# The chunk loop of a selective scan on eight cores: TensorE's work in pairs of chunks, log decays spread in pairs, VectorE's decays left in PSUM

## The chip, the cores and the metric

One Trainium2 chip, eight cores. Each core takes two of the sixteen images and shares nothing with the others. The metric is the device time of the slowest core in microseconds. Engines are named as in the profile: PE is TensorE (PEld its weight loads), DVE VectorE, ACT ScalarE, POOL GpSimd, SP the queue that issues DMAs.

## The reference

Two residual layers on x of 16 x 64 x 64 x 96. Layer 0 is a group norm, an up-sampling, two products with a quadratic between them, and a low-pass. Layer 1, where the change is, is a group norm, a projection to 192 channels, a 3x3 depthwise convolution with SiLU, and a selective scan of the image in four directions (rows and columns, forward and backward), with 6 heads of 32 channels and a state of 16 for each:

```
decay = exp(dt * As);  xu = dt[..., None] * us
h = dec[:, :, None, None] * h + xu_t[..., None] * b_t[:, :, None, :]
y = einsum('bkdn,bkn->bkd', h, c_t)          # for each of the 4096 tokens in turn
ys + us * Dsr, merged over the directions, layer norm, @ w_out
```

## The kernel before

Each core works through its two images, and each image through two scan orders `o`: order 0 takes the image's rows as chunks, order 1 its columns, so that a chunk of Q=64 tokens is strided in memory. Both directions of an order are done together, one on partitions 0 to 63, the other on 64 to 127. An order has NC=64 chunks and three phases between meetings of all engines: preparation (B and C of all chunks, softplus, sums of logs), the chunk loop, and the carry of states between chunks. The change touches the chunk loop, which so runs four times (image 0 order 0, image 0 order 1, image 1 order 0, image 1 order 1: loops 1 to 4 below), and one step of the preparation (`a_in_halves`).

The chunk loop is software-pipelined by hand. `skewed([(k, op), ...])` calls at each tick t every op for chunk t+k, in that order, on its engine; each engine runs its own list in order, and they meet through semaphores. For chunk c:
- ACT `copy_u_twice` (L1063) copies the chunk's u into `ud`; PE `turn_u` (L810) transposes it into bank c%2 (two matmuls); DVE `scale_u` (L1510) multiplies it out of PSUM by dt into `up`.
- DVE `spread_a` (L1501) writes the log decays, split into two fp16 halves `a16`, times a triangle `tri16` into `r16`, 2 x 384 elements a chunk, in a ring of two chunks; PE `log_decay` (L827) sums them with two fp16 matmuls into bank 2+c%2; ACT `decay` (L1136) takes the exponential into `ee`, 128x384 fp32 in SBUF; `weigh_g` (L384) multiplies it by the masked C.B product `gm` into `mk`: on DVE for even chunks, on POOL for odd ones (`on_pool`, SHARE is 2 for both orders).
- POOL `weigh_b` (L1234 in the loop) makes the weighted B of the chunk, 128x96, up to eight chunks ahead (BRING).
- PE `add_state` (L848), called at odd chunks, sums the states of two chunks into banks 4 and 5 (48 small matmuls); ACT `state_in` (L1128, two instructions) empties them.
- PE `inner` (L862, twelve matmuls in the trace) multiplies `up` by `mk` into banks 6 and 7. Every fourth chunk ACT `keep_inner` (L1143, order 0) or DVE `add_inner` (L1527, order 1, over columns) takes the bank.

PE's list is `skewed([(0, turn_u_later), (0, log_decay), (-2, add_state), (-3, inner)])`, DVE's `[(1, spread_a), (0, scale_u), (-1, weigh_g_main), (-5, add_inner)]`, ACT's `[(2, copy_u_later), (0, decay), (-3, state_in), (-5, keep_inner)]`, POOL's `[(0, weigh_b), (-1, weigh_g_share)]`. The last of ACT's list says that the two banks of a pair of chunks are emptied right behind the exponential three chunks on. `add_state` waits for the pair before it with

```
pe.wait_ge(dh_read, n0 // 2 + p)
```

A decay bank is free for the next chunk when ACT has read it (`reuse(pe, e_ready, n0, c, 2)`).

## Time and profile before

| what | us |
|---|---|
| median of 3 runs (1416.9 to 1422.7) | 1418.7 |
| the profiled execution, its own time | 1422.0 |
| its span on the slowest core (the others 1408.8 to 1414.9) | 1420.2 |
| PE, PEld, DVE, ACT, POOL busy | 1286, 926, 859, 662, 434 |
| the four chunk loops together | 406 |

The profile is that of the slowest core. The busy times are sums over phases with different limits; a matmul's end is modelled, so a busy PE need not be at its peak. For this change the chunk loops are read by themselves, and within them one pair of chunks: who waits for whom, and from which start to which start.

### The profile page before, as it was taken

To read this page: it belongs to the slowest core of one execution; us is meant where nothing else is said; L and a number is where in the kernel's file an instruction comes from. 1 tells how busy PE (TensorE), PEld (TensorE's weight loads), DVE (VectorE), ACT (ScalarE), POOL (GpSimd) and SP (SyncE) were. 2 spreads that over 40 slices of the span, in tenths; PEclk is the share of its full clock that TensorE was granted. 3 is DMA by queue.
4 is the path that set the end of the run, shared out by engine and by line. 5 is a ranking of instruction groups with operands and counts; after the bars stand their busy time and mean duration, and the time that the engine had idled before them with its cause. 6 is when DMAs were issued, how large, how long until landed. Compare 5 with 4: busy or idle time off the path is not lost.

```text
span 1420.2 us, 45873 instructions; the slowest of 8 cores (1408.8 to 1420.2 us)
## 1 busy us (share of the span) xinstructions
PE 1286.2 (91%) x19976; PEld 926.3 (65%) x19976; DVE 858.5 (60%) x1338; ACT 662.3 (47%) x1506; POOL 433.9 (31%) x665
## 2 busy tenths in 40 slices
PE   4999999988989988879989999999898999888897
PEld 4977873455557954547988778534555588545587
DVE  2522247959872269994553122598699523999664
ACT  2344314446664446664333443145466544566451
POOL 7000000006664116565220000000276640456650
PEclk9999999999999999999979999999999999999998
DMA  5000000001000010010010000000100000100001
GB/s 85 2 1 1 1 1 0 1 2 26 4 4 2 3 24 3 4 38 12 13 34 2 1 1 1 0 0 1 25 4 4 3 3 2 25 4 4 3 3 46
DMA packets 25734, 13.86 MB, mean 10 GB/s; under 512 B 24704, under 2 KB 25280, under 8 KB 25408
## 3 DMA queue, kind: packets, MB, share of 16 engines
q1 hardware_dynamic: 24336, 10.62, 3.7%
q8 instruction: 161, 2.64, 0.8%
q10 hardware_dynamic: 1200, 0.30, 0.2%
q14 instruction: 37, 0.30, 0.1%
HBM read 4.57 MB, written 3.15 MB: 5 GB/s over the span
## 4 chain that ended last, share of the span: by engine, by line
PE 72%; DVE 18%; issue 5%; ACT 2%; DMA 1%; DVEq 1%; ACTq 0%; SPq 0%; PEldq 0%
PE bank L919 9%; PE bank L668 7%; PE bank L656 7%; PE bank L902 5%; DVE r L1501 4%; PE bank L716 4%; PE bank L862 4%; PE bank L827 4%; DVE arena L1406 4%; PE bank L744 3%; PE bank L758 3%; PE bank L636 3%; PE bank L848 3%; DVE arena L1527 3%; PE bank L810 3%
## 5 line engine op out<-in xcount | busy, mean ns | idle before, releaser
L1234 POOL TENSOR_TENSOR arena<-wsuf,arena 128x96 f32<-128x96 f32 x256 | 123.4, 500 | 398.5 <-DVEq L345 398.5
L1501 DVE TENSOR_TENSOR r<-a,tri 128x768 f16<-128x768 f16 x256 | 225.1, 880 | 0.8 <-PE bank L827 0.7
L384 POOL TENSOR_TENSOR arena<-arena 128x384 f32<-128x384 f32 x128 | 149.0, 1164 | 131.6 <-ACT arena L1136 119.3
L1136 ACT ACTIVATE arena<-bank 128x384 f32<-128x384 f32 x256 | 125.7, 491 | 130.3 <-PE bank L827 129.5
L827 PE MATMUL bank<-r,after 128*128 128x384 f16 x512 | 130.5, 338 | 37.5 <-DVE r L1501 36.1
L1234 POOL TENSOR_TENSOR arena<-ecum,arena 128x96 f32<-128x96 f32 x256 | 118.2, 493 | 105.6 <-PE bank L902 93.7
L1063 ACT ACTIVATE arena<-arena 96x256 f32<-96x256 f32 x256 | 135.6, 531 | 2.7 <-DVEq L345 2.7
L1550 DVE TENSOR_TENSOR arena<-arena,bank 96x512 f32<-96x512 f32 x64 | 63.9, 998 | 120.3 <-PE bank L919 120.0
L1385 DVE COPY arena<-bank 96x384 f32<-96x384 f32 x48 | 39.3, 818 | 157.4 <-PE bank L668 157.4
L1015 ACT ACTIVATE arena<-bank,bias 128x384 f32<-128x384 f32 x144 | 83.3, 581 | 107.5 <-PE bank L656 104.3
L1406 DVE SCALAR_TENSOR_TENSOR arena<-arena,wconv 96x1024 f32<-96x1024 f32 x88 | 112.2, 1280 | 26.4 <-ACT arena L1041 23.9
L919 PE MATMUL bank<-arena 32*32 32x128 f32 x3072 | 125.2, 271 | 0.0
L1167 ACT ACTIVATE arena<-bank 96x512 f32<-96x512 f32 x128 | 72.7, 587 | 103.0 <-PE bank L902 103.0
L919 PEld LDWEIGHTS bank<-arena 32*32 32x32 f32 x3072 | 110.6, 131 | 10.9 <-issue 10.9
L668 PEld LDWEIGHTS bank<-w2s,arena 128*96 128x96 f32 x1152 | 105.2, 165 | 13.4 <-issue 7.3
L862 PE MATMUL bank<-arena 128*32 128x64 f32 x3072 | 108.5, 225 | 3.0 <-issue 3.0
L656 PE MATMUL bank<-arena,w1s 96*128 96x384 f32 x288 | 103.6, 498 | 4.3 <-DVEq L345 3.4
L716 PE MATMUL bank<-arena,diag 128*96 128x512 f32 x224 | 103.8, 610 | 4.0 <-ACT arena L1035 4.0
L668 PE MATMUL bank<-w2s,arena 128*96 128x96 f32 x1152 | 105.4, 248 | 0.0
L810 PE MATMUL bank<-cst,arena 96*128 96x96 f32 x512 | 99.1, 277 | 5.8 <-DVEq L345 4.8
L848 PEld LDWEIGHTS bank<-arena 64*32 64x32 f32 x6144 | 66.3, 107 | 52.1 <-DVE arena L1510 29.6
L862 PEld LDWEIGHTS bank<-arena 128*32 128x32 f32 x3072 | 67.6, 109 | 47.8 <-issue 37.3
(166 smaller groups left out, 2065.4 us busy)
## 6 DMA issues: line engine op xcount, KB each, us to landing
arena<-dec SPq DMA_DIRECT2D x4, 780.0 KB, 6.8
arena<-in_x SPq DMA_DIRECT2D x2, 1536.0 KB, 12.7
out<-arena SPq DMA_DIRECT2D x8, 384.0 KB, 3.1
cst<-in_consts SPq DMA_DIRECT2D x1, 483.0 KB, 6.2
wbc<-in_wbc SPq DMA_DIRECT2D x1, 192.0 KB, 5.8
arena<-in_W2T ACTq DMA_DIRECT2D x1, 144.0 KB, 7.9
arena<-in_W ACTq DMA_DIRECT2D x1, 144.0 KB, 14.2
w1t<-in_W1T SPq DMA_DIRECT2D x1, 144.0 KB, 14.5
```

The lines of the kernel that those rows point to most:

```text
L384: return eng.tensor_tensor(mk[:, c % WRING].rearrange("p (r t) -> p r t", r=R), ee[:, c % WRING].rearrange("p (r t) -> p r t", r=R), gm3[: ...
L656: mm(bank[3 * (t % 2) + k][:, 0:NROW * GRID], w1s[0:C, 128 * k:128 * k + 128], xu3[:, NROW * t:NROW * (t + 1), :], start=True, stop=True). ...
L668: i = mm(o, sq[:, t % 2, k, h * GRID:(h + 1) * GRID], w2s[:, k, :], start=(k == 0), stop=(k == KH - 1))
L716: i = mm(bank[4 + j % 4][0:C, :], diag[:, first + t, :], xp4p[:, g, 8 * r + t // 3:8 * (r + 1) + t // 3, t % 3:t % 3 + W], start=(t == 0), ...
L810: i = nc.tensor.transpose(bank[c % 2][:, g * C:(g + 1) * C], ud[0:C, c % 4, g].rearrange("p k t -> p (k t)"), ident(C))
L827: i = mm(bank[2 + c % 2][:, 0:R * Q], after16[:, :], part, start=(k == 0), stop=(k == 1))
L862: i = mm(y_bank(q)[32 * r:32 * r + 32, g, k, :], up[:, c % 4, h * DH:(h + 1) * DH], mk[:, c % WRING, h * Q:(h + 1) * Q], start=True, stop= ...
L919: i = mm(y_bank(q)[rows, :, 2 * h + k, :], entering(r, d, 2 * p + k), ch[rows, p % 4, k, :, d, :], start=(d == 0), stop=(d == 1), skip_gro ...
L1063: ac(ud[0:C, c % 4], chunk(u4, o, c).unsqueeze(2).broadcast_to((C, HALF, 2, Q)), ACT.Copy).then_inc(uc_ready, 1)
L1234: return tt(own_rows(c), rc(weight)[:, c, :].rearrange("p (g r) -> p g r", g=HALF).unsqueeze(3).broadcast_to((128, HALF, RH, N)), tok3[:, ...
L1406: i = v.scalar_tensor_tensor(dst, src, wconv[0:C, g, t:t + 1], dst, ALU.mult, ALU.add)
L1501: v.tensor_tensor(r16[:, c % 2].rearrange("p k (t r) -> p k t r", r=R), a16[:, :, R * c:R * c + R].unsqueeze(2).broadcast_to((128, 2, Q, R ...
```

## The change

- PE's list is written out by pairs: two chunks' turns and decays, then the state sums of the pair before, then two inner products (chunks 2p-3 and 2p-2).
- `spread_a` makes two chunks in one instruction, two chunks ahead instead of one; `a16` is laid out by chunk for it, and `r16` moves into the arena with two pairs (four chunks).
- For the even chunks, which DVE weighs, ACT writes the exponential back into its PSUM bank, and DVE reads it there; the bank is free when DVE has weighed it. For the odd ones it still goes to `ee` in SBUF, now a ring of two.

```diff
@@ -143,8 +143,7 @@
         dt = sb("dt", NC * R)
         aa = sb("aa", NC * R)
 
-        a16 = sb("a16", 2 * NC * R, F16)[:, :].rearrange("p (k n) -> p k n", k=2)
-        r16 = sb("r16", 2 * 2 * Q * R, F16)[:, :].rearrange("p (s k n) -> p s k n", s=2, k=2)
+        a16 = sb("a16", 2 * NC * R, F16)[:, :].rearrange("p (c k r) -> p c k r", k=2, r=R)
         rstds = sb("rstds", 4 * NBLK)[:, :].rearrange("p (i n) -> p i n", i=4)
         wsuf = sb("wsuf", NC * R)
         ecum = sb("ecum", NC * R)
@@ -152,7 +151,7 @@
         dec = sb("dec", 2 * SLOT)
 
         xT = sb("xT", L)
-        ARENA = 40660
+        ARENA = 40872
 
         arena = sb("arena", ARENA)
 
@@ -205,9 +204,10 @@
         ud = take(4 * HALF * 2 * Q, ring_at0).rearrange("p (s g k t) -> p s g k t", s=4, g=HALF, k=2)
         up = take(4 * R * DH).rearrange("p (s n) -> p s n", s=4)
         ring_at = at[0]
-        ee = take(WRING * R * Q).rearrange("p (s n) -> p s n", s=WRING)
+        ee = take(WRING // 2 * R * Q).rearrange("p (s n) -> p s n", s=WRING // 2)
         mk = take(WRING * R * Q).rearrange("p (s n) -> p s n", s=WRING)
 
+        r16 = take(2 * 4 * Q * R // 2).bitcast(F16).rearrange("p (s k n) -> p s k n", s=2, k=4)
         decf = take(NST)
 
         ch = take(4 * 4 * HALF * Q, ring_at0).rearrange("p (s k g d t) -> p s k g d t", s=4, k=2, g=HALF, d=2)
@@ -380,8 +380,8 @@
         def on_pool(o, c):
             return c % SHARE[o] == SHARE[o] - 1
 
-        def weigh_g(eng, c):
-            return eng.tensor_tensor(mk[:, c % WRING].rearrange("p (r t) -> p r t", r=R), ee[:, c % WRING].rearrange("p (r t) -> p r t", r=R),
+        def weigh_g(eng, c, decays):
+            return eng.tensor_tensor(mk[:, c % WRING].rearrange("p (r t) -> p r t", r=R), decays,
                                      gm3[:, c, :].unsqueeze(1).broadcast_to((128, R, Q)), ALU.mult)
 
         def weighed(eng, img, o, c):
@@ -820,10 +820,14 @@
 
                     def log_decay(c):
 
-                        pe.wait_ge(r_ready, n0 + (c + 1))
-                        reuse(pe, e_ready, n0, c, 2)
-
-                        for k, part in enumerate((r16[:, c % 2, 0, :], r16[:, c % 2, 1, :])):
+                        pe.wait_ge(r_ready, n0 // 2 + (c // 2 + 1))
+                        if c >= 2:
+                            if on_pool(o, c - 2):
+                                pe.wait_ge(e_ready, n0 + (c - 1))
+                            else:
+                                weighed(pe, img, o, c - 2)
+
+                        for k, part in enumerate((r16[:, c // 2 % 2, c % 2 * 2, :], r16[:, c // 2 % 2, c % 2 * 2 + 1, :])):
                             i = mm(bank[2 + c % 2][:, 0:R * Q], after16[:, :], part, start=(k == 0), stop=(k == 1))
                         i.then_inc(d_ready, 1)
 
@@ -863,7 +867,16 @@
                                    mk[:, c % WRING, h * Q:(h + 1) * Q], start=True, stop=True, skip_group_check=True)
                         i.then_inc(inner_ready, 1)
 
-                    skewed([(0, turn_u_later), (0, log_decay), (-2, add_state), (-3, inner)])
+                    for p in range(NP + 2):
+                        for c in (2 * p, 2 * p + 1):
+                            if c < NC:
+                                turn_u_later(c)
+                                log_decay(c)
+                        if 0 < p <= NP:
+                            add_state(2 * p - 1)
+                        for c in (2 * p - 3, 2 * p - 2):
+                            if 0 <= c < NC:
+                                inner(c)
                     ph.end()
 
 
@@ -1131,9 +1144,13 @@
 
                     def decay(c):
                         act.wait_ge(d_ready, n0 + (c + 1))
-                        if c >= WRING:
-                            weighed(act, img, o, c - WRING)
-                        ac(ee[:, c % WRING, :].rearrange("p (r t) -> p r t", r=R), bank[2 + c % 2][:, 0:R * Q].rearrange("p (t r) -> p r t", r=R), ACT.Exp).then_inc(e_ready, 1)
+                        d = bank[2 + c % 2][:, 0:R * Q]
+                        if on_pool(o, c):
+                            if c >= WRING:
+                                weighed(act, img, o, c - WRING)
+                            ac(ee[:, c // 2 % (WRING // 2), :].rearrange("p (r t) -> p r t", r=R), d.rearrange("p (t r) -> p r t", r=R), ACT.Exp).then_inc(e_ready, 1)
+                        else:
+                            ac(d, d, ACT.Exp).then_inc(e_ready, 1)
 
                     def keep_inner(c):
 
@@ -1241,7 +1258,7 @@
 
                         pool.wait_ge(e_ready, n0 + (c + 1))
                         reuse(pool, inner_ready, n0, c, WRING)
-                        weigh_g(nc.gpsimd, c).then_inc(m_pool, 1)
+                        weigh_g(nc.gpsimd, c, ee[:, c // 2 % (WRING // 2)].rearrange("p (r t) -> p r t", r=R)).then_inc(m_pool, 1)
 
 
                     def weigh_b(c):
@@ -1469,8 +1486,8 @@
 
 
                         own(v.tensor_scalar(aclip[:, :], aa[:, :], -1000.0, None, ALU.max))
-                        own(v.tensor_copy(a16[:, 0, :], aclip[:, :]))
-                        own(v.tensor_tensor(a16[:, 1, :], aclip[:, :], a16[:, 0, :], ALU.subtract))
+                        own(v.tensor_copy(a16[:, :, 0, :], rc(aclip)))
+                        own(v.tensor_tensor(a16[:, :, 1, :], rc(aclip), a16[:, :, 0, :], ALU.subtract))
 
                     SOFTPLUS = {EARLY: log_dt, EARLY + 1: one_plus, EARLY + 2: dt_and_a, EARLY + 3: a_in_halves}
 
@@ -1497,10 +1514,13 @@
                     ph.end()
 
                     def spread_a(c):
-                        reuse(dve, d_ready, n0, c, 2)
-                        v.tensor_tensor(r16[:, c % 2].rearrange("p k (t r) -> p k t r", r=R),
-                                        a16[:, :, R * c:R * c + R].unsqueeze(2).broadcast_to((128, 2, Q, R)),
-                                        tri16[:, :].rearrange("p (t r) -> p t r", r=R).unsqueeze(1).broadcast_to((128, 2, Q, R)),
+
+                        if c % 2:
+                            return
+                        reuse(dve, d_ready, n0, c + 1, 4)
+                        v.tensor_tensor(r16[:, c // 2 % 2].rearrange("p k (t r) -> p k t r", r=R),
+                                        a16[:, c:c + 2].rearrange("p c k r -> p (c k) r").unsqueeze(2).broadcast_to((128, 4, Q, R)),
+                                        tri16[:, :].rearrange("p (t r) -> p t r", r=R).unsqueeze(1).broadcast_to((128, 4, Q, R)),
                                         ALU.mult).then_inc(r_ready, 1)
 
                     def scale_u(c):
@@ -1518,7 +1538,7 @@
 
                         dve.wait_ge(e_ready, n0 + (c + 1))
                         reuse(dve, inner_ready, n0, c, WRING)
-                        weigh_g(v, c).then_inc(m_dve, 1)
+                        weigh_g(v, c, bank[2 + c % 2][:, 0:R * Q].rearrange("p (t r) -> p r t", r=R)).then_inc(m_dve, 1)
 
                     def add_inner(c):
                         q, k = divmod(c, YB)
@@ -1528,7 +1548,7 @@
 
                     v.memset(state(0)[:, :, 0:1], 0.0)
                     v.memset(state(1)[:, :, NC:SLOT], 0.0)
-                    skewed([(1, spread_a), (0, scale_u), (-1, weigh_g_main), (-5, add_inner)])
+                    skewed([(2, spread_a), (0, scale_u), (-1, weigh_g_main), (-5, add_inner)])
                     ph.end()
```

PE, in the middle of the loop, before: a turn (L810), a decay (L827), an inner (L862), and with the second chunk of the pair the state sums (L848) between decay and inner.

```order
L810 MATMUL bank<-cst,arena 128x96 x2
L827 MATMUL bank<-r,after 128x384 x2
L862 MATMUL bank<-arena 32x64 x6
L810 MATMUL bank<-cst,arena 128x96 x2
L827 MATMUL bank<-r,after 128x384 x2
L848 MATMUL bank<-arena 32x32 x24
L862 MATMUL bank<-arena 32x64 x6
```

And with the change, where the decay is L831, the state sums L852 and the inner L866 (the program counts a float32 matmul once, the trace twice):

```order
L810 MATMUL bank<-cst,arena 128x96 x2
L831 MATMUL bank<-arena,after 128x384 x2
L810 MATMUL bank<-cst,arena 128x96 x2
L831 MATMUL bank<-arena,after 128x384 x2
L852 MATMUL bank<-arena 32x32 x24
L866 MATMUL bank<-arena 32x64 x12
```

The first inner of the pair has moved from behind the first decay to behind the state sums, ahead of which the second turn now stands directly behind the first decay.

DVE, at the same place, before: spread (L1501), scale_u (L1510), weigh (L384).

```order
L1501 TENSOR_TENSOR r<-a,tri 128x768
L1510 TENSOR_TENSOR arena<-bank,dt 128x192
L1501 TENSOR_TENSOR r<-a,tri 128x768
L1510 TENSOR_TENSOR arena<-bank,dt 128x192
L384 TENSOR_TENSOR arena<-arena 128x384
```

And with the change, where the spread is L1521 and scale_u L1530:

```order
L1521 TENSOR_TENSOR arena<-a,tri 128x1536
L1530 TENSOR_TENSOR arena<-bank,dt 128x192 x2
L384 TENSOR_TENSOR arena<-bank,arena 128x384
L1521 TENSOR_TENSOR arena<-a,tri 128x1536
L1530 TENSOR_TENSOR arena<-bank,dt 128x192 x2
L384 TENSOR_TENSOR arena<-bank,arena 128x384
```

Two spreads of 768 have become one of 1536, with both scale_u behind it, and the weigh reads a bank.

ACT, at the same place, before: exponential (L1136), state_in (L1128), copy of u (L1063).

```order
L1136 ACTIVATE arena<-bank 128x384
L1128 ACTIVATE arena<-bank 96x32x2 x2
L1063 ACTIVATE arena<-arena 96x256
L1136 ACTIVATE arena<-bank 128x384
L1063 ACTIVATE arena<-arena 96x256
L1136 ACTIVATE arena<-bank 128x384
```

And with the change, where the exponentials are L1151 (to the arena) and L1153 (in its bank), state_in L1141 and the copy L1076:

```order
L1153 ACTIVATE bank<-bank 128x384
L1141 ACTIVATE arena<-bank 96x32x2 x2
L1076 ACTIVATE arena<-arena 96x256
L1151 ACTIVATE arena<-bank 128x384
L1076 ACTIVATE arena<-arena 96x256
L1153 ACTIVATE bank<-bank 128x384
```

Only the target of the exponential ahead of state_in has changed; the order is the same.

## Rows read from the trace of the kernel before

**Rows 1.** Two chunk loops: length, then each engine's busy time (instructions), granted clock

```profile
323.10:419.30 96.20, 86.00 (x2560) 55.20 (x2560) 83.67 (x162) 63.20 (x206) 65.78 (x96) 0.98 0.07 12
524.20:631.20 107.00, 90.39 (x2560) 54.14 (x2560) 106.20 (x178) 71.19 (x190) 66.45 (x96) 0.98 0.05 10
```

**Rows 2.** Decay matmuls L827, loops 1, 2, 3: duration ns min/median/max, first and last start

```profile
L827 PE MATMUL bank<-r,after x128: 322/327/528, 324.0 to 414.4; 128*128 128x384 f16 x128
...
L827 PE MATMUL bank<-r,after x128: 323/327/527, 525.1 to 628.3; 128*128 128x384 f16 x128
...
L827 PE MATMUL bank<-r,after x128: 323/327/528, 1019.4 to 1110.7; 128*128 128x384 f16 x128
```

**Rows 3.** Timeline, order 0: start us, us, engine, line, operation, out<-in, count

```profile
361.50 0.39 PE L810 MATMUL bank<-cst,arena 96*128 96x96 f32 x2
361.73 0.49 PE L827 MATMUL bank<-r,after 128*128 128x384 f16 x2
362.15 0.42 PE L862 MATMUL bank<-arena 128*32 128x64 f32 x12
362.25 0.49 ACT L1136 ACTIVATE arena<-bank 128x384 f32<-128x384 f32 x1 [1.38 <-PE bank L827]
362.50 0.38 PE L810 MATMUL bank<-cst,arena 96*128 96x96 f32 x2
362.64 0.35 ACT L1128 ACTIVATE arena<-bank 96x64 f32<-96x64 f32 x2
362.72 0.49 PE L827 MATMUL bank<-r,after 128*128 128x384 f16 x2
363.14 0.62 PE L848 MATMUL bank<-arena 64*32 64x32 f32 x48
363.69 0.42 PE L862 MATMUL bank<-arena 128*32 128x64 f32 x12
```

**Rows 4.** Timeline, order 0, state sums after an issue gap (in brackets: idle before)

```profile
352.16 0.23 PEld L848 LDWEIGHTS bank<-arena 64*32 64x32 f32 x24 [1.07 <-issue]
...
360.90 0.32 PE L848 MATMUL bank<-arena 64*32 64x32 f32 x17 [0.91 <-issue]
```

**Rows 5.** Waits of loop 2: us in total, times, longest us

```profile
PEld bank L827 <- DVE r L1501: 25.1, 47, 1.1
...
PEld bank L862 <- issue: 9.5, 30, 0.3
```

**Rows 6.** Timeline of DVE, loop 2

```profile
550.68 1.31 DVE L1527 TENSOR_TENSOR arena<-arena,bank 96x512 f32<-96x512 f32 x1
551.90 1.16 DVE L1501 TENSOR_TENSOR r<-a,tri 128x768 f16<-128x768 f16 x1
...
553.25 0.73 DVE L384 TENSOR_TENSOR arena<-arena 128x384 f32<-128x384 f32 x1
...
554.65 0.54 DVE L1501 TENSOR_TENSOR r<-a,tri 128x768 f16<-128x768 f16 x1
555.11 0.34 DVE L1510 TENSOR_TENSOR arena<-bank,dt 128x192 f32<-128x192 f32 x1
555.38 0.54 DVE L384 TENSOR_TENSOR arena<-arena 128x384 f32<-128x384 f32 x1
```

**Rows 7.** Timeline of POOL, the same stretch

```profile
551.64 1.00 POOL L384 TENSOR_TENSOR arena<-arena 128x384 f32<-128x384 f32 x1 [0.64 <-ACT arena L1136]
552.61 0.97 POOL L1234 TENSOR_TENSOR arena<-wsuf,arena 128x96 f32<-128x96 f32 x2
```

**Rows 8.** Line L1510 (scale_u), loop 2: duration ns min/median/max

```profile
L1510 DVE TENSOR_TENSOR arena<-bank,dt x64: 340/343/351, 525.6 to 628.2; 128x192 f32<-128x192 f32 x64
```

**Rows 9.** Line L1489, whole trace: duration ns min/median/max

```profile
L1489 DVE COPY arena<-bank x20: 692/693/694, 291.0 to 1217.2; 64x512 f32<-64x512 f32 x20
```

**Rows 10.** Timeline of PE, last two inner products of loop 2

```profile
630.25 0.65 PE L862 MATMUL bank<-arena 128*32 128x64 f32 x24
```

**Rows 11.** Group of ScalarE's copies of u, loop 2: busy us, mean ns

```profile
L1063 ACT ACTIVATE arena<-arena 96x256 f32<-96x256 f32 x62 | 40.1, 648 | 0.7 <-DVEq L345 0.7
```

## The prediction

> **What bounds the kernel now.** The profiled execution took 1422.0 us, 1420.2 of them the span. The change touches only the chunk loop of each scan order, which runs four times, so I read the table of stretches first: the loops take 96.2, 107.0 and then the same two again, 406 us in all, at a granted clock of 0.98 [rows 1], so the clock is left out of the sum. In order 0 (rows of the image) neither engine is full: PE 86, DVE 84 of 96.2. In order 1 (columns) DVE is busy 106.2 of 107.0. The starts of the first and last decay matmul give the pace, 63 chunks apart: 90.4, 103.2 and 91.3 us [rows 2], the fourth loop again 103.2 (1221.3 to 1324.5). That is 2.87 to 2.90 us a pair of chunks in order 0 and 3.28 in order 1.
>
> Then the timeline, for who sets that pace. With PE free to run [rows 3], a pair is, start to start: turn 0.23 (361.50 to 361.73), decay 0.42 (to 362.15), inner 0.35, turn 0.22, decay 0.42, state sums 0.55 (363.14 to 363.69), and an inner again: 2.55. On top of it come issue gaps of some 0.9 us in the middle of the state sums, ended at 352.16 and 360.90, so every 8.7 us [rows 4]. In order 1 the table of waits has PE's weight loads waiting 25.1 us for the spreads, while its issue waits ahead of the inners are at most 0.3 [rows 5].
>
> DVE's cost is start to start, since one instruction begins some 0.07 us before the row of the last ends [rows 6]: spread 0.47 (554.65 to 555.11), scale_u 0.27, weigh 0.47 (its row of 0.54 less the 0.07), and add_inner of order 1 1.22 every fourth chunk (550.68 to 551.90). Unheld, a pair would take 2 x 0.47 + 2 x 0.27 + 0.47 = 1.95, and 0.61 more in order 1: 2.56. It takes 3.28; the rest is held time. The rows show by whom. The spread at 551.90 lasts 1.16 and ends at 553.06, 0.42 behind the end of POOL's product (551.64 + 1.00); the weigh at 553.25 ends at 553.98, 0.40 behind POOL's pair of small ones (552.61 + 0.97) [rows 6, 7]. 0.40 us is the work itself, so both stood still until the POOL instruction was over. The scale_u, which reads PSUM and one SBUF operand, is never held: 340 to 351 ns over 64 [rows 8].
>
> The Trainium skill ("SBUF — State Buffer", section "SBUF: two separate sides") calls the shared ports an exclusive lock held for the whole instruction, and names a VectorE instruction with two SBUF inputs as one that takes part. By that rule the weigh that reads PSUM leaves the contest; the trace agrees in those rows of scale_u.
>
> **The change, part by part.**
> *Spread in pairs.* 128 instructions of 1536 elements for 256 of 768. Unheld row 0.54, of which 0.40 is work and 0.07 the part that shows start to start; a pair costs 0.80 + 0.07 = 0.87 for 0.94. It can be held once a pair instead of twice. Above, nothing excludes that it is held by a whole POOL product, 1.00 [rows 7]; below, zero.
> *Weigh from PSUM.* The trace has no such read with a step of six elements. Nearest: scale_u, 192 elements from PSUM, 0.34 [rows 8], so 0.14 beyond 0.20 of work; the SBUF weigh, 0.54 with 0.40 of work [rows 6], has the same 0.14. DVE's copy out of PSUM takes 692 to 694 ns, with step 1 in order 0 and with step 8 in order 1 [rows 9]. So I take 0.47 and no holding; the upper bound is each element at twice the time, +0.40 a pair.
> The Trainium skill ("VectorE: DVE Perf Modes", the section on the TRN2 errata) gives VectorE 62 cycles more for a PSUM source, which at 0.96 GHz would be an estimated 65 ns an instruction, 4 us over the 64 of order 1; the two equal remainders above speak against it, and the sum would be 1392 by it.
> *ScalarE's exponential in place.* Read from PSUM and written to SBUF it takes 0.49 [rows 3]. A write to PSUM isn't in the trace; by the rows ScalarE is busy 63 and 71 us of 96 and 107 [rows 1], so 0.1 more or less on each of 32 a loop stays under that cover: nothing. Were the cover gone, 0.1 would be 3 us a loop.
> *The halves of a* are written in runs of six: 0.2 us more at most, four times, nothing.
> *TensorE's order.* Two inners back to back occur at the end of a loop: 24 matmuls, 0.65 from first to last [rows 10], where twelve alone have 0.42 [rows 3]. So the second costs 0.23, not 0.35. Turn straight behind a decay has no row; the two decay matmuls are 0.17 apart, so 0.33 at least and 0.42 at most, the value of today. PE's pair becomes 0.22 + 0.33 + 0.22 + 0.42 + 0.55 + 0.35 + 0.23 = 2.33.
> *The wait that takes this away.* The state sums of pair p need state_in of pair p-2 in their bank emptied, and ScalarE issues that behind the exponential of the even chunk. From the turn's start (361.50): decay +0.23, exponential +0.75 (362.25), state_in +1.14 to +1.49 (362.64 + 0.35) [rows 3]. Today an inner stands ahead of the sums, which start at +1.64 (363.14) and find it done. Now they would be due at 0.22 + 0.33 + 0.22 + 0.42 = +1.20 and wait until about +1.54. Behind PE's wait are both inners and the next turn. PE's pair is 1.54 + 0.55 + 0.35 + 0.23 = 2.67, and I add 0.03 for issue gaps: where PE waits each pair today, in order 1, they have all but gone [rows 5]. So 2.70; with none 2.67, with one of 0.9 kept every 8.7 us 2.95, which would take order 0's gain away.
> *DVE under this order, order 0.* 0.87 + 2 x 0.27 + 0.47 = 1.88 a pair. Its weigh ends near +1.8 (exponential +0.75 to +1.24, then 0.47), before the odd chunk's exponential, which ScalarE starts behind state_in and a copy near +1.75 and ends near +2.24; the spread so starts ahead of POOL's product and is held only by a small one, up to 0.48. 2.36 is under 2.70: PE and ScalarE set the pace. Gain: 181.7 - 63 x 2.70 = 11.6 us over both loops.
> *DVE, order 1.* 1.88 + 0.61 = 2.49 a pair, before holding. ScalarE's copies are strided there (0.65 on average [rows 11]), so the odd exponential ends near +2.47 and POOL's product begins at +2.55. With add_inner in the pair, DVE's weigh ends near +2.66: POOL is first, by 0.11, and the spread waits until its product is done, 0.87 behind the weigh's end. The next weigh so ends 0.87 + 0.87 + 2 x 0.27 + 0.47 = 2.75 behind the first, POOL's next product runs from 2.35 to 3.35 on that scale, and the spread waits 0.61. With add_inner that pair ends at 6.45, when the third product (5.08 to 6.08) is over and only a small one holds, 0.12; the fourth product finds the spread ahead of it, 0. Two pairs take 6.45 and the next two 5.27 by turns, 2.93 a pair. Bounds: never held 2.70 (PE again), held by a whole product each pair 3.49. Gain: 206.4 - 63 x 2.93 = 21.8 us.
> *Start of each loop.* The first decay waits for 1536 elements instead of 768, and the second spread stands ahead of the first scale_u: 0.4 + some 0.1, four times, 2 us.
> Sum: 1422.0 + 2 - 11.6 - 21.8 = 1390.6, 31.4 less. The median of the runs is 1418.7, 3.3 below the profiled one: 1387, said as 1388.
>
> **Rivals.**
> A. *The ports never bite*: the spread gets in ahead of POOL each time, and order 1 runs at PE's 2.70 as well. 2 - 11.6 - (206.4 - 170.1 = 36.3) = -46: 1373. For it: one holding a pair instead of three chances. Against: 0.11 us is the whole margin of POOL over DVE in order 1. Were the state_in wait absent too, 2.60 with issue gaps, 13 less: 1360.
> B. *The PSUM read with a step of six is slow*, +0.40 a pair: order 0 is covered (2.76 against 2.70), order 1 runs at 3.33: +3.4. 2 - 11.6 + 3.4 = -6: 1413. Against it stand the equal copies [rows 9].
> C. *The longer spread is held by a whole product of POOL in every pair* (slower). 2.88 in order 0: -0.3; 3.49 in order 1: 219.9, +13.5. With 2 for the starts, +15: 1434. It decides from about 0.88 us held a pair; today order 1 loses 3.28 - 2.56 = 0.72 a pair in three holdings. For it: the product and the spread are both released by the same exponentials, so their meeting repeats. The same lock rule of the Trainium skill stands behind it. Against: one product a pair is at most met once, and a DVE that is late meets it finished.
> D. *It comes to nothing*: the state_in wait eats PE's gain in order 0, and in order 1 the holding stays 0.72 a pair: 2.87 x 63 = 180.8, 3.21 x 63 = 202.2, so 2 - 0.9 - 4.2 = -3: 1416.
>
> **How the numbers follow.** Forecast 0.55, A 0.20, B 0.10, C 0.08, D 0.07. Below or above 0.5% (7 us, about what a measurement of this kernel can tell from no change) of 1418.7: faster is the forecast, A and a third of B, 0.78; same the rest of B and most of D, 0.13; slower C and a rest, 0.09. The range goes from between A and its extreme, 1366, to B, 1412. The likeliest case's own is 1377 to 1400 (2.75 to 3.1 in order 1).
>
> **What would show it.** Rows of the spread near 0.94 unheld and 1.4 to 1.9 held, 128 of them; DVE's weigh at 0.54 to 0.56 with no tail; 24 matmuls in a row for the inners; PE waiting for state_in of ScalarE some 0.3 us ahead of the state sums; loops of about 91 and 96 us. It is wrong if PE does not wait there, if the weigh grows beyond 0.6, or if the spread's mean in order 1 is over 1.7.

## The result, and the profile after

The changed kernel takes 1459.9 us (median of 4 runs, 1458.6 to 1479.0) against 1420.7 of the kernel before (4 runs, 1416.9 to 1422.8): a ratio of 1.031, 95% interval 1.022 to 1.040. Forecast was 1388. It is slower, by a mechanism that none of the rivals named. The medians given here and below leave out the slow executions, in which the cores of a die show a lower granted clock: one each in experiments 2, 4, 6 and 10, four in experiment 11.

The profiled execution's span is 1458.2 us, 38.0 more than before. The table of stretches for the first two chunk loops comes first, from the first to the last decay, with the columns of [rows 1].

```profile
322.60:429.50 106.90, 78.20 (x2399) 54.34 (x2400) 65.95 (x125) 58.88 (x196) 71.81 (x94) 0.97 0.05 9
538.30:645.40 107.10, 77.98 (x2400) 53.96 (x2400) 82.79 (x139) 66.38 (x182) 71.53 (x94) 0.98 0.04 8
```

The line of the decay matmuls comes second, loops 1 to 4, with the columns of [rows 2].

```profile
L831 PE MATMUL bank<-arena,after x128: 322/323/528, 322.6 to 429.5; 128*128 128x384 f16 x128
...
L831 PE MATMUL bank<-arena,after x128: 322/323/528, 538.3 to 645.4; 128*128 128x384 f16 x128
...
L831 PE MATMUL bank<-arena,after x128: 322/323/528, 1035.5 to 1142.7; 128*128 128x384 f16 x128
...
L831 PE MATMUL bank<-arena,after x128: 322/323/528, 1254.3 to 1361.3; 128*128 128x384 f16 x128
```

The four loops take 106.9, 107.1, 107.2 and 107.0 us where they took 90.4, 103.2, 91.3 and 103.2: 40.1 more together, so all of the loss is here. Two things stand out. The orders no longer differ, though order 1 has 17 us more of VectorE's work (82.8 against 66.0 busy): the pace no longer depends on how much work an engine has. And no engine is near full: PE 78, DVE 66 and 83, POOL 72 of 107. That speaks for a ring of waits: each of several instructions waits for the one before it, and the first for the last.

Then the table of waits of loop 1, with the columns of [rows 5].

```profile
ACT bank L1153 <- PE bank L831: 48.7, 32, 1.8
DVE arena L1530 <- PE bank L866: 42.0, 30, 2.4
...
PE bank L831 <- DVE arena L384: 16.6, 30, 0.7
PE bank L852 <- POOL arena L1251: 10.9, 26, 0.4
```

VectorE's scale_u (L1530) waits 30 times, once a pair, for the inner products (L866), up to 2.4 us. The timeline gives the ring, one turn of it (start us, length, engine, line, operation, idle before):

```profile
582.19 0.49 PE L831 MATMUL bank<-arena,after 128*128 128x384 f16 x2 [0.56 <-DVE arena L384]
...
582.71 0.48 ACT L1153 ACTIVATE bank<-bank 128x384 f32<-128x384 f32 x1 [1.29 <-PE bank L831]
...
583.10 0.34 ACT L1141 ACTIVATE arena<-bank 96x64 f32<-96x64 f32 x2
...
583.58 0.61 PE L852 MATMUL bank<-arena 64*32 64x32 f32 x48 [0.41 <-POOL arena L1251]
...
584.12 0.65 PE L866 MATMUL bank<-arena 128*32 128x64 f32 x24
...
584.68 0.36 DVE L1530 TENSOR_TENSOR arena<-bank,dt 128x192 f32<-128x192 f32 x1 [1.34 <-PE bank L866]
...
584.72 0.99 POOL L384 TENSOR_TENSOR arena<-arena 128x384 f32<-128x384 f32 x1 [1.14 <-PE bank L866]
584.95 0.55 DVE L384 TENSOR_TENSOR arena<-bank,arena 128x384 f32<-128x384 f32 x1
585.41 1.11 DVE L1521 TENSOR_TENSOR arena<-a,tri 128x1536 f16<-128x1536 f16 x1
...
585.64 0.49 PE L831 MATMUL bank<-arena,after 128*128 128x384 f16 x2 [0.56 <-DVE arena L384]
```

From start to start, each number leading up to what it names: the exponential of the even decay 0.52, state_in 0.39, the state sums 0.48, the two inners 0.54, scale_u 0.56, the weigh 0.27, the next even decay 0.69. That is 3.45 a pair; with its first and last pairs a loop averages 3.40. What closes it is this line of `scale_u`, which the change did not touch:

```
reuse(dve, inner_ready, n0, c, 4)      # up has four buffers: wait for inner(c-4)
```

scale_u of chunk 2p+1 waits for inner(2p-3). In the old list that inner came right behind the first decay of its tick; in the new one it stands behind the second decay and the state sums. The weigh of chunk 2p stands behind that scale_u in VectorE's list, and since the even decays now stay in PSUM, the decay of 2p+2 waits for that weigh to free its bank. The exponential behind it, state_in behind that, the state sums behind state_in: and the inner again.

The row of the state sums names POOL's weighted B (L1251) as releaser, and the page's chain gives POOL 17% of the span. The one that ends at 583.58 belongs to a later pair, so the theory that POOL closes the ring was tested too (experiment 3).

### The profile page after: what moved, and what is told of

Same layout as the page of the kernel before. It is cut to its first block, busy times and chain, and to the rows that moved or that the text cites. A ratio compares the mean times of both kernels' runs of the same rounds, so it can differ in the third digit from the quotient of the medians.

```text
span 1458.2 us, 45625 instructions; the slowest of 8 cores (1450.4 to 1458.2 us)
## 1 busy us (share of the span) xinstructions
PE 1254.5 (86%) x19976; PEld 932.7 (64%) x19976; DVE 779.1 (53%) x1210; ACT 655.2 (45%) x1506; POOL 463.0 (32%) x665
## 3 DMA queue, kind: packets, MB, share of 16 engines
HBM read 4.57 MB, written 3.15 MB: 5 GB/s over the span
## 4 chain that ended last, share of the span: by engine, by line
PE 67%; POOL 17%; DVE 8%; issue 3%; ACT 3%; DMA 1%; DVEq 1%; ACTq 0%; POOLq 0%; SPq 0%; PEldq 0%
POOL arena L1251 10%; PE bank L932 8%; POOL arena L384 7%; PE bank L668 7%; PE bank L656 7%; PE bank L852 5%; PE bank L915 4%; PE bank L716 4%; PE bank L866 4%; DVE arena L1423 4%; PE bank L744 3%; PE bank L758 3%; PE bank L636 3%; PE bank L644 2%; PE bank L954 2%
## 5 line engine op out<-in xcount | busy, mean ns | idle before, releaser
L1251 POOL TENSOR_TENSOR arena<-wsuf,arena 128x96 f32<-128x96 f32 x256 | 169.3, 680 | 396.9 <-DVEq L345 396.9
L831 PE MATMUL bank<-arena,after 128*128 128x384 f16 x512 | 130.2, 338 | 68.8 <-DVE arena L384 66.7
L384 POOL TENSOR_TENSOR arena<-arena 128x384 f32<-128x384 f32 x128 | 131.1, 1024 | 149.1 <-PE bank L866 112.3
L1530 DVE TENSOR_TENSOR arena<-bank,dt 128x192 f32<-128x192 f32 x256 | 89.7, 351 | 138.0 <-PE bank L866 132.2
L1251 POOL TENSOR_TENSOR arena<-ecum,arena 128x96 f32<-128x96 f32 x256 | 119.3, 497 | 101.3 <-PE bank L915 89.7
L1153 ACT ACTIVATE bank<-bank 128x384 f32<-128x384 f32 x128 | 61.0, 477 | 180.3 <-PE bank L831 180.2
L1521 DVE TENSOR_TENSOR arena<-a,tri 128x1536 f16<-128x1536 f16 x128 | 140.6, 1100 | 0.0
L1076 ACT ACTIVATE arena<-arena 96x256 f32<-96x256 f32 x256 | 137.5, 539 | 2.7 <-DVEq L345 2.7
L852 PEld LDWEIGHTS bank<-arena 64*32 64x32 f32 x6144 | 68.3, 108 | 99.3 <-DVE arena L1530 91.5
L1028 ACT ACTIVATE arena<-bank,bias 128x384 f32<-128x384 f32 x144 | 83.6, 582 | 107.2 <-PE bank L656 104.0
L852 PE MATMUL bank<-arena 64*32 64x32 f32 x6144 | 79.3, 199 | 53.0 <-POOL arena L1251 44.5
L932 PEld LDWEIGHTS bank<-arena 32*32 32x32 f32 x3072 | 110.6, 131 | 10.9 <-issue 10.9
L831 PEld LDWEIGHTS bank<-arena,after 128*128 128x128 f16 x512 | 41.0, 99 | 90.2 <-issue 87.2
```

The lines of the kernel that those rows point to most:

```text
L384: return eng.tensor_tensor(mk[:, c % WRING].rearrange("p (r t) -> p r t", r=R), decays, gm3[:, c, :].unsqueeze(1).broadcast_to((128, R, Q) ...
L831: i = mm(bank[2 + c % 2][:, 0:R * Q], after16[:, :], part, start=(k == 0), stop=(k == 1))
L852: i = mm(bank[4 + d][32 * r:32 * r + 32, k * DH:(k + 1) * DH], bcw[part, (c - 1 + k) % BRING, g, 32 * r:32 * r + 32], up[part, (c - 1 + k) ...
L932: i = mm(y_bank(q)[rows, :, 2 * h + k, :], entering(r, d, 2 * p + k), ch[rows, p % 4, k, :, d, :], start=(d == 0), stop=(d == 1), skip_gro ...
L1076: ac(ud[0:C, c % 4], chunk(u4, o, c).unsqueeze(2).broadcast_to((C, HALF, 2, Q)), ACT.Copy).then_inc(uc_ready, 1)
L1251: return tt(own_rows(c), rc(weight)[:, c, :].rearrange("p (g r) -> p g r", g=HALF).unsqueeze(3).broadcast_to((128, HALF, RH, N)), tok3[:, ...
```

## The experiments

Each edit is to the changed kernel unless said. Ratios are to the kernel before on the same chip: 1417.8 us beside experiments 1 to 4, 1417.6 beside 5 to 8, 1419.8 beside 9 and 10, 1415.7 beside 11 and 12. A difference of a few us between experiments on different chips shows nothing by itself. The loops are those of the slowest core, in 10 of core 1 and in 12 of core 3.

| experiment | us | ratio, 95% interval | loops 1 to 4 |
|---|---|---|---|
| before | 1420.7 | 1 | 90.4, 103.2, 91.3, 103.2 |
| changed | 1459.9 | 1.031, 1.022 to 1.040 | 106.9, 107.1, 107.2, 107.0 |
| 1 weigh first | 1416.9 | 1.000, 0.999 to 1.001 | 89.6, 99.8, 91.3, 99.0 |
| 2 six buffers | 1407.3 | 0.992, 0.990 to 0.995 | 91.5, 92.3, 90.9, 93.0 |
| 3 POOL ahead | 1459.3 | 1.030, 1.027 to 1.033 | 107.0 to 107.2 |
| 4 state_in first | 1410.1 | 0.994, 0.992 to 0.997 | 93.4, 97.6, 93.5, 97.4 |
| 5 old PE order | 1395.5 | 0.984, 0.980 to 0.987 | 90.3, 92.0, 87.8, 91.1 |
| 6 PE order alone | 1484.2 | 1.045, 1.041 to 1.049 | 112.6, 115.1, 112.5, 115.2 |
| 7 six buffers, state_in first | 1361.5 | 0.961, 0.957 to 0.964 | 79.5, 86.5, 79.6, 85.4 |
| 8 weigh first, state_in first | 1378.7 | 0.972, 0.968 to 0.976 | 81.1, 92.7, 81.6, 91.9 |
| 9 as 7, old PE order | 1367.6 | 0.964, 0.961 to 0.967 | 83.9, 86.2, 82.6, 86.2 |
| 10 as 7, weigh first | 1357.2 | 0.957, 0.953 to 0.961 | 78.8, 83.5, 79.6, 83.9 |
| 11 before, state_in first | 1417.4 | 1.001, 0.999 to 1.002 | 91.4, 103.3, 91.3, 103.3 |
| 12 old PE order, state_in first | 1362.4 | 0.965, 0.960 to 0.971 | 80.9, 84.7, 80.5, 85.5 |

**1. The weigh ahead of scale_u in VectorE's list.** It takes the weigh out of the ring.

```diff
-skewed([(2, spread_a), (0, scale_u), (-1, weigh_g_main), (-5, add_inner)])
+skewed([(2, spread_a), (-1, weigh_g_main), (0, scale_u), (-5, add_inner)])
```

> VectorE's list with the weigh ahead of scale_u; nothing else changed. Theory 1 (a ring through VectorE): the decay of chunk 2p+2 waits for the weigh of chunk 2p in its bank, which stands in VectorE's list behind scale_u of 2p+1, which waits for the inner product of 2p-3, now behind the state sums. Then this order cuts the ring: a pair falls from 3.39 us to 2.7 to 2.8 in order 0 and 2.7 to 3.0 in order 1, so some 1390 us (1375 to 1410) for 1460. Theory 2 (what the chain of work names: the state sums wait for GpSimd's small products, and GpSimd's product for the inner): nothing of that ring is touched, 1460. Theory 3 (the spread of 1536 elements holds GpSimd and is held by it): 1460 too.

43 us come back, and theories 2 and 3, which gave 1460, fall. The range of theory 1, 1375 to 1410, is missed by 7 us: order 1 takes 3.15 a pair, not 2.7 to 3.0. In order 0 the wait that the prediction spoke of is now the one that ends last, and VectorE's spread is held in nearly every pair (over 1.4 us in 55 of 60, in order 1 in 31 of 60):

```profile
360.62 0.36 DVE L1530 TENSOR_TENSOR arena<-bank,dt 128x192 f32<-128x192 f32 x1 [0.38 <-PE bank L866]
...
360.66 1.00 POOL L384 TENSOR_TENSOR arena<-arena 128x384 f32<-128x384 f32 x1 [0.64 <-PE bank L866]
...
360.89 1.58 DVE L1521 TENSOR_TENSOR arena<-a,tri 128x1536 f16<-128x1536 f16 x1
...
361.62 1.37 POOL L1251 TENSOR_TENSOR arena<-wsuf,arena 128x96 f32<-128x96 f32 x2
...
362.27 0.61 PE L852 MATMUL bank<-arena 64*32 64x32 f32 x48 [0.41 <-ACT arena L1141]
```

The same inner products release scale_u and POOL's product, so the spread right behind scale_u starts inside the product. The product ends at 361.66; 0.80 of work more is 362.46, where the spread's row ends (362.47). So the spread stood still until the product was over, as rival C had it. By the Trainium skill's rule of the exclusive lock ("SBUF — State Buffer", section "SBUF: two separate sides") it should, and the trace agrees.

**2. Six buffers instead of four for the scaled u.** scale_u then waits for inner(2p-5). TensorE's two readers of `up` count by six as well.

```diff
-        ARENA = 40872
+        ARENA = 41256
-        up = take(4 * R * DH).rearrange("p (s n) -> p s n", s=4)
+        up = take(6 * R * DH).rearrange("p (s n) -> p s n", s=6)
-                        reuse(dve, inner_ready, n0, c, 4)
+                        reuse(dve, inner_ready, n0, c, 6)
```

> The changed kernel with the buffer of scaled u in a ring of six chunks instead of four, so that scale_u of 2p+1 needs the inner product of 2p-5 and not of 2p-3; the lists stay. Theory 1: the same ring is cut at its other link, 1390 us (1375 to 1410). Theory 2 and theory 3: 1460, since GpSimd's own buffer keeps its ring of four.

The only change is the number of buffers, and it gives 1407.3: 52.6 us less than the changed kernel, at the upper end of what theory 1 expected. Timeline, order 0:

```profile
359.91 0.49 PE L831 MATMUL bank<-arena,after 128*128 128x384 f16 x2
...
361.86 0.65 PE L866 MATMUL bank<-arena 128*32 128x64 f32 x24
...
362.65 0.49 PE L831 MATMUL bank<-arena,after 128*128 128x384 f16 x2
...
363.40 0.65 POOL L1251 TENSOR_TENSOR arena<-wsuf,arena 128x96 f32<-128x96 f32 x2
363.57 0.34 ACT L1141 ACTIVATE arena<-bank 96x64 f32<-96x64 f32 x2
...
364.06 0.56 PE L852 MATMUL bank<-arena 64*32 64x32 f32 x43 [0.41 <-POOL arena L1251]
...
364.91 0.26 PE L852 MATMUL bank<-arena 64*32 64x32 f32 x5 [0.29 <-issue]
```

From the first decay of one pair at 359.91 to that of the next at 362.65 it is 2.74, with the state sums behind state_in, which ends at 363.91 (the row names POOL, whose L1251 ends at 364.05; experiment 7 shows which of the two it is). The last row is an issue gap, in the middle of the state sums. With those gaps the loop's mean over its 31.5 pairs is 91.5 / 31.5 = 2.90.

**3. POOL's weighted B two chunks further ahead**, against the releaser that the chain names.

```diff
-skewed([(0, weigh_b), (-1, weigh_g_share)])
+skewed([(2, weigh_b), (-1, weigh_g_share)])
```

> GpSimd makes the weighted B two chunks earlier in its list. Theory 2: the state sums no longer wait for it, the 0.4 us in front of them goes and GpSimd's ring is cut; faster than 1440. Theory 1: the small products only end near the start of the state sums by chance; 1460 within 5 us, and a pair still takes 3.46 in steady state. Theory 3: 1460 as well.

1459.3, nothing gained: every loop is at 107.0 to 107.2. The state sums' row still names POOL with 0.42, so the name was a coincidence of times.

**4. state_in ahead of the exponential in ScalarE's list.** It shortens the ring.

```diff
-skewed([(2, copy_u_later), (0, decay), (-3, state_in), (-5, keep_inner)])
+skewed([(2, copy_u_later), (-3, state_in), (0, decay), (-5, keep_inner)])
```

> ScalarE empties the state banks ahead of the exponential of the even chunk instead of behind it. Theory 1: the wait of the state sums for it is a link of the ring (0.39 + 0.34 + 0.14 us from the exponential's start); without it the sums follow the second decay after 0.42, the pair shortens by about 0.4, 126 pairs, so some 1408 us (1398 to 1420). Theory 2: the sums wait for GpSimd, 1460.

```profile
361.31 0.36 DVE L1530 TENSOR_TENSOR arena<-bank,dt 128x192 f32<-128x192 f32 x1 [1.06 <-PE bank L866]
...
361.58 0.55 DVE L384 TENSOR_TENSOR arena<-bank,arena 128x384 f32<-128x384 f32 x1
...
362.27 0.48 PE L831 MATMUL bank<-arena,after 128*128 128x384 f16 x2 [0.56 <-DVE arena L384]
...
363.18 0.62 PE L852 MATMUL bank<-arena 64*32 64x32 f32 x48
...
363.74 0.65 PE L866 MATMUL bank<-arena 128*32 128x64 f32 x24
...
364.29 0.36 DVE L1530 TENSOR_TENSOR arena<-bank,dt 128x192 f32<-128x192 f32 x1 [0.86 <-PE bank L866]
```

It takes 1410.1, within its range. The ring is still there, without ScalarE in it: scale_u to weigh 0.27, to the decay 0.69, PE's own order to the state sums 0.91, to the inners 0.56, and 0.55 to the next scale_u (364.29): 2.98.

**5. TensorE's old order in the changed kernel**: pairs of spreads and decays in PSUM alone.

```diff
-for p in range(NP + 2): ... (the list by pairs)
+skewed([(0, turn_u_later), (0, log_decay), (-2, add_state), (-3, inner)])
```

> The changed kernel with TensorE's list as before: spread in pairs and decays in PSUM alone. Ring theory: the inner product of 2p-3 comes behind the first decay again, so scale_u of 2p+1 and the weigh behind it are in time, and the decay's wait for the weigh costs nothing; TensorE 2.55 us a pair and issue gaps, 2.8 in order 0, 2.9 in order 1, some 1397 us (1385 to 1410). Rival: the weigh from PSUM or the long spread is what costs, then over 1425.

**6. TensorE's new order in the kernel before**, and nothing else of the change.

> The kernel before with TensorE's new list alone; decays go to SBUF, spreads by one chunk. Ring theory: the decay of 2p+2 needs only the exponential, but the spread of 2p+3 stands behind the weigh of 2p and scale_u of 2p+1, so a longer ring is left: inner to scale_u 0.2, 0.27, weigh 0.47, spread 0.47 to 1.1, decay 0.42, state sums 0.55, inner 0.35: about 3.1 to 3.3 us a pair in order 0 and 3.4 in order 1, 1425 to 1445 us. Rival: the order costs only together with the decays in PSUM, then 1418 or less.

1395.5 and 1484.2: VectorE's two edits gain 22 us in the old order (no run tells them apart), TensorE's order costs 67 alone and 64 on top of them. The ring needs no decay in PSUM. In experiment 6 it closes through the second spread, which stands behind the weigh:

```profile
360.30 0.65 PE L862 MATMUL bank<-arena 128*32 128x64 f32 x24
360.85 0.36 DVE L1519 TENSOR_TENSOR arena<-bank,dt 128x192 f32<-128x192 f32 x1 [0.86 <-PE bank L862]
...
360.89 1.00 POOL L384 TENSOR_TENSOR arena<-arena 128x384 f32<-128x384 f32 x1 [1.42 <-PE bank L862]
...
361.13 1.18 DVE L384 TENSOR_TENSOR arena<-arena 128x384 f32<-128x384 f32 x1
...
362.23 0.70 DVE L1510 TENSOR_TENSOR r<-a,tri 128x768 f16<-128x768 f16 x1
...
362.98 0.50 PE L827 MATMUL bank<-r,after 128*128 128x384 f16 x2 [1.22 <-DVE r L1510]
```

One turn is 3.66 (360.30 to 363.96, where the next inners start). It missed its expectation, 3.1 to 3.3 a pair, upwards because the weigh from SBUF starts inside POOL's product and is held in nearly every pair (1.18 for 0.54).

**7 and 8. Two cures at a time**: six buffers with state_in first, and both lists with four buffers.

> Both waits cut: scaled u in a ring of six, and ScalarE empties the state banks ahead of the exponential. TensorE's pair without a wait is 2.33 us; with its issue gaps 2.6 in order 0 (2.74 and gaps before this), 2.8 in order 1, where VectorE takes 2.49 and what it is held. Some 1380 us (1370 to 1395). Rival: the issue gaps grow by what the wait gives back, or VectorE is held more, then within 5 us of 1405.

> No memory added: weigh ahead of scale_u on VectorE, state_in ahead of the exponential on ScalarE. VectorE stands between: scale_u of 2p+1 still waits for the inner of 2p-3, and the spread behind it starts together with GpSimd's product, which the same inner releases, so that it is held (1.58 us in the run with the weigh first). VectorE needs some 2.6 to 2.7 a pair in order 0 and 3.2 in order 1: 1405 to 1415. Rival: state_in was the bound in order 0, then 1395.

Both came out better than expected, 1361.5 and 1378.7. The expectations let the two cures overlap more than they do. Taking the ring away leaves the wait for state_in, state_in first leaves the ring, and the gains of 52.6 and 49.8 add up to 102.4 where 98.4 was measured. In experiment 8, where scale_u still waits and the spread is still held, they overlap by 12: 43.0 and 49.8, 81.2 measured. PE's rows of experiment 7, order 0:

```profile
356.91 0.39 PE L810 MATMUL bank<-cst,arena 96*128 96x96 f32 x2
...
357.13 0.49 PE L831 MATMUL bank<-arena,after 128*128 128x384 f16 x2
...
357.46 0.33 PE L810 MATMUL bank<-cst,arena 96*128 96x96 f32 x2
357.63 0.49 PE L831 MATMUL bank<-arena,after 128*128 128x384 f16 x2
...
358.05 0.62 PE L852 MATMUL bank<-arena 64*32 64x32 f32 x48
...
358.60 0.65 PE L866 MATMUL bank<-arena 128*32 128x64 f32 x24
...
359.18 0.38 PE L810 MATMUL bank<-cst,arena 96*128 96x96 f32 x2
```

This is TensorE unwaited: 0.22 + 0.33 + 0.17 + 0.42 + 0.55 + 0.58 = 2.27 a pair.

**9 and 10. Experiment 7 with TensorE's old order, and with the weigh first.**

> The version with a ring of six for the scaled u and ScalarE's state_in ahead of the exponential, with TensorE's list as it was before the change. If TensorE's new order is worth what the forecast gave it (two inners at 0.58 for 0.70 and a turn behind a decay, some 0.25 us a pair, once neither the ring nor state_in holds it), this kernel stays near 1390 (1383 to 1397): the old order waited for neither of the two, its pair in order 0 stays at 2.77 to 2.85. The rival says that state_in first is what gives, in either order: then it comes to 1370 or less, and TensorE's order is worth under 10 us.

> The version with a ring of six and state_in first, and VectorE's list with the weigh ahead of both scale_u as well. With six buffers scale_u waits for nothing that the weigh stands behind, so by the ring theory the list's order is worth nothing more: 1358 to 1366. The rival is the holding: with the weigh earlier the spread starts earlier and meets POOL's product at another point; in order 1, at 2.66 a pair where order 0 takes 2.34, that can give up to 63 x 0.2 x 2 = 25 us, or cost it (1375 or more) if the spread is held by a whole product each pair, as it is in the kernel with the weigh first and four buffers (1.57).

The rival of experiment 9 was right: 1367.6. By this comparison TensorE's new order is worth some 6 us, with intervals of the two ratios that overlap, and state_in first is what gave. The weigh first adds nothing that can be told from none (1357.2 against 1361.5 on another chip, intervals that overlap), though it is the lowest median of all.

**11 and 12. state_in first in the kernel before, and in experiment 5.**

> The kernel before with one edit: ScalarE empties the state banks ahead of the exponential of its tick instead of behind it. By the waits in its trace TensorE never waits for state_in there, so by the theory that only named waits count it is worth nothing (1412 to 1423). The rival comes from the old TensorE order with six buffers and state_in first, 1367.6 against 1395.5 with four and state_in behind: if the list's order is what gave those 28 us, then here order 0 (2.87 to 2.90 a pair) falls towards 2.6, and order 1 stays at VectorE's 3.28, so 1400 or less.

> The changed kernel with the old TensorE order, four buffers for the scaled u, and state_in ahead of the exponential. The old order does not wait on the ring of four (inner of 2p-3 comes ahead of the state sums there), so by the ring theory the two more buffers were worth nothing in it: 1364 to 1371, as with six. The rival is that the ring gave part of the 28 us between 1395.5 and 1367.6 in that order too: 1375 to 1395.

In the kernel before it is worth nothing, as the theory had it. In experiment 5 it is worth 33 us by the medians, 28 of them in the four loops (mean of the eight cores), and the two more buffers of experiment 9 nothing: 1362.4, with four buffers, no more memory and the old order of TensorE. That can't be told from experiment 7. PE's waits in loop 1 on core 3, experiment 5 first:

```profile
PE bank L852 <- issue: 5.1, 9, 0.8
...
PE bank L810 <- issue: 0.9, 2, 0.6
PE bank L866 <- issue: 0.8, 2, 0.6
```

and experiment 12:

```profile
PE bank L866 <- issue: 0.8, 1, 0.8
```

What went away is the issue gaps. Summed from the rows as idle of PE over 0.15 us, mean of the eight cores, all four loops: 27.5 us in experiment 5 (25.9 of it issue gaps), 2.4 in 12. In order 0 the pair is 2.55 in both, as [rows 3] add up without gaps, and 31.5 x 2.55 = 80.3 against a loop of 80.9.

Experiment 7 has 26.9 us of idle, 17.9 of it issue gaps and 8.4 waits for VectorE's weigh. In order 0 TensorE's new order does save its 0.28 a pair, 17.6 us in the two loops, but they are only 5.2 shorter than in experiment 12 (157.2 and 162.4, mean of the cores): 8.0 go to issue gaps that the old order doesn't have, and the last 4.4 stay open. In order 1 it saves nothing (170.7 and 170.2); VectorE is near full there, 82.1 of 86.5 us in experiment 7:

```profile
513.60:600.10 86.50, 77.06 (x2400) 55.06 (x2400) 82.06 (x139) 67.74 (x184) 80.89 (x94) 0.95 0.05 10
```

In the kernel before, the same swap of experiment 11 takes the issue gaps away as well, from 5.3 us to 0.8, but its loops stay as long: TensorE waits there for VectorE's spreads, 37.1 us in the four loops and 40.3 after the swap.

## Why the prediction was wrong

**The step that failed** is the one on the wait: "PE's pair is 1.54 + 0.55 + 0.35 + 0.23 = 2.67", with "Behind PE's wait are both inners and the next turn". It names what is queued behind the waiting instruction on its own engine and stops there. Who waits for those inners was not asked: VectorE's scale_u, whose buffers come free with them. The walk of VectorE ("Its weigh ends near +1.8", two scale_u at 0.27 each, unwaited) so had the weigh right behind its exponential; it starts 1.76 us behind the exponential's end (583.19 to 584.95), and "PE and ScalarE set the pace" fell in both orders. Its price is 1459.9 - 1407.3 = 52.6 us (experiment 2).

**A term mis-sized**: "I add 0.03 for issue gaps". With the ring gone, order 0 ran at 91.5 and 90.9, 182.4 for a forecast of 63 x 2.70 = 170.1. The steady pair is 2.74, 2.5 us of that. Of the other 9.8, issue gaps take 5.4 on this core, and the rest isn't resolved. The prediction had named this bound ("with one of 0.9 kept every 8.7 us 2.95"), and 2.90 came near it.

The reading behind the term was too narrow: [rows 4] are of the slowest core, whose issue gaps come to 6.6 us in loop 1. On core 3 of the same execution they are 0.6, its loop is as long (91.4), and TensorE waits for VectorE's spreads instead:

```profile
PE bank L827 <- DVE r L1501: 5.8, 25, 0.6
```

**Right by luck**: order 1 came to 92.3 and 93.0 in experiment 2, 2.94 a pair for 2.93. The forecast had VectorE set that pace, its spread held 0.40 a pair on average. There the spread's median is 0.95, unheld, VectorE is busy 79.3 of 92.3 us, and TensorE waits ahead of the state sums as in order 0 (12.0 us a loop, mean of the cores). Two sums are off as well, by little: TensorE's terms add up to 2.32, not 2.33, and the second two pairs of VectorE's walk to 5.10, not 5.27, which would make 2.89 a pair.

**What held**, each by its row.
- Weigh from PSUM: forecast 0.54 to 0.56 and no tail. The line of the changed kernel, whole trace (ns min/median/max), has no held one among 128. In the ring above it starts inside POOL's product (584.95; the product runs from 584.72 to 585.71) and takes 0.55, where the weigh from SBUF of experiment 6 takes 1.18. Rival B falls. The Trainium skill ("VectorE: DVE Perf Modes", the section on the TRN2 errata) gives 62 cycles more for a PSUM source, an estimated 65 ns at 0.96 GHz; they do not show here, 548 ns against 0.54 us from SBUF [rows 6].

```profile
L384 DVE TENSOR_TENSOR arena<-bank,arena x128: 541/548/558, 324.0 to 1363.4; 128x384 f32<-128x384 f32 x128
```

- The spread unheld: forecast 0.94, 0.95 in experiment 2 and 0.96 to 0.97 in order 0 of 7 (in order 1 of 7 up to 1.74, three of 30 a loop over 1.4). In the changed kernel its median was 1.11, since it starts inside POOL's product and stands still for its last 0.3 (in the ring above 585.71 + 0.80 = 586.51, its own end 586.52). Its mean over loops 1 and 2 was 1.10, far under the 1.7 that was set as a sign of failure.
- ScalarE's exponential in place: nothing; 0.477 against 0.49 into SBUF.
- Turn straight behind a decay: 0.33 to 0.42 forecast, 0.33; two inners 0.58 forecast, 0.58. The second turn took 0.17, not 0.22. PE's pair 2.33 forecast, 2.27 measured.
- The wait of the state sums for state_in: forecast 2.67, 2.74 in experiments 1 and 2. It was real: with the ring gone, curing it gives 46 us more (1407.3 to 1361.5).
- Start of the loops, +2: not to be seen. From the last decay of loop 1 to the first of loop 2 it is 108.8 us for 110.7, and from loop 3 to loop 4 111.6 for 110.6, and the cores of one execution differ by more. The halves of a, put at nothing, lie in the same stretches.
- The gain of VectorE's edits by themselves: 22 us in the old order (experiment 5), nearly all in order 1 (23.3 of 26.9 us over the four loops, slowest cores).

Slower had 9 chances in 100, because the only slow rival was the contest for the ports; none was a ring through a buffer. And with the ring cured the kernel is at 1407.3, still 19 us above the forecast of 1388.

## What to carry to other kernels

When an instruction is moved back in one engine's list, list every semaphore that it raises and every `reuse` that waits for it, with the number of buffers, and then what stands behind each of those waits in its own list; a list that runs in order turns one late instruction into a late engine. When all loops take the same time with unequal work and no engine is full, look for a ring, add up one turn of it, and ask which wait ends last once it is gone. Try the small reordering in each version anew: the same swap of two calls on ScalarE was worth nothing in the kernel before, where TensorE waited for VectorE, and some 30 us after VectorE's edits. And read issue gaps on every core, not on the slowest alone.

## What the runs showed of the hardware that was not expected

**Issue gaps belong to places in the program, and can be made to vanish.** In the 12th state sums of loop 1 the gap in the kernel before comes after the 31st of the 48 matmuls and leaves 17 [rows 4]. In experiments 5 and 9, with the same order of TensorE, it comes at the same place (slowest core of each):

```profile
359.95 0.32 PE L852 MATMUL bank<-arena 64*32 64x32 f32 x17 [0.71 <-issue]
```

```profile
357.55 0.32 PE L852 MATMUL bank<-arena 64*32 64x32 f32 x17 [0.17 <-issue]
```

No semaphore is waited on there, and on seven of the eight cores of experiment 5 the gap sits at this matmul, with lengths from 0.37 to 0.93 us; in the kernel before on three. Experiments 11 and 12 have none there on any core. A fixed place and no wait point to the supply of instructions; that is argued, not shown, and why ScalarE's order and TensorE's own decide whether the gap shows stays open.

**Held on both sides.** POOL's two small products (L1251) take 0.65 us in experiment 2 and 1.37 in experiment 1, where they stand beside the spread of 1536 elements (rows in these two experiments).
